# Shift of V in three chained transfers, and empty rows copied from two finished blocks

## The edit

The shift of V becomes three transfers a slot: the first 32 rows (128 KB), then the low half of the columns of the other 96 rows (192 KB), then the high half (192 KB). The first is issued as soon as the transfers of the slot before have landed and the product that read the old V2 is done, each of the others when the one ahead has landed; the low half needs only the first half of V. The first two empty blocks are written as before, in slot 0. Each later pair is one copy of these two within the outer memory, in 16 pieces, issued when the slot's shift and the copy of the slot before have landed.

```diff
@@ SP's program
                 for u in range(SLOTS):
                     t, l = u % TILES, u // (B * TILES)
+                    wait(sp, pv_full, u - TILES + 1)
+                    wait(sp, v2_high, 16 * u)
+                    if t:
+                        sp.dma_start(V2[0:WIN, t, :], V[P - WIN:P, t - 1, :]).then_inc(v2_wrap, 16)
+                        sp.wait_ge(v2_wrap, 16 * wraps(u))
+                    sp.wait_ge(v_done, 2 * u + 1)
+                    sp.dma_start(V2[WIN:P, t, 0:512], V[0:P - WIN, t, 0:512]).then_inc(v2_low, 16)
                     sp.wait_ge(v_done, 2 * u + 2)
-                    wait(sp, pv_full, u - TILES + 1)
-                    sp.dma_start(V2[WIN:P, t, :], V[0:P - WIN, t, :]).then_inc(v2_in[t], 16)
-                    if t:
-                        sp.dma_start(V2[0:WIN, t, :], V[P - WIN:P, t - 1, :]).then_inc(v2_in[t], 16)
+                    sp.wait_ge(v2_low, 16 * (u + 1))
+                    sp.dma_start(V2[WIN:P, t, 512:INNER], V[0:P - WIN, t, 512:INNER]).then_inc(v2_high, 16)
...
-                    for i in range(2 * u, min(2 * u + 2, REGION)):
-                        sp.dma_start(sorted_h[i * P:(i + 1) * P, :], const_h[:, C_EMPTY:C_EMPTY + ROW]).then_inc(emptied, 16)
+                    if u == 0:
+                        for i in range(2):
+                            sp.dma_start(sorted_h[i * P:(i + 1) * P, :], const_h[:, C_EMPTY:C_EMPTY + ROW]).then_inc(empty_in, 16)
+                    elif 2 * u < REGION:
+                        n = min(2, REGION - 2 * u)
+                        sp.wait_ge(empty_in, 32)
+                        sp.wait_ge(v2_high, 16 * (u + 1))
+                        wait(sp, emptied, 16 * (u - 1))
+                        sp.dma_start(sorted_h[2 * u * P:(2 * u + n) * P, :].rearrange("(a b) d -> a (b d)", a=16),
+                                     sorted_h[0:n * P, :].rearrange("(a b) d -> a (b d)", a=16)).then_inc(emptied, 16)
@@ ACT, before it overwrites a tile of V
-                            act.wait_ge(v2_in[t + 1], shifted(u - TILES + 1))
+                            act.wait_ge(v2_wrap, 16 * wraps(u - TILES + 1))
@@ PE, before the product with V2 and V
-                    pe.wait_ge(v2_in[t], shifted(u))
+                    pe.wait_ge(v2_high, 16 * (u + 1))
```

More of the change, by code:

```diff
@@ L686, in windowed_layers @@
                  "mv_done", "ve_done", "rstd_done", "xn_done", "norm_t_full", "norm_t_done", "up_full", "gelu_done",
-                 "hid_done", "down_full", "xs_done", "leave_full", "leave_done", "emptied",
+                 "hid_done", "down_full", "xs_done", "leave_full", "leave_done", "emptied", "empty_in", "v2_wrap", "v2_low", "v2_high",
                  "f_in", "f_x_done", "f_st_done", "f_stats", "f_ve_done", "f_rstd", "f_normed", "fw_full", "fw_done", "fc_full", "fc_done", "fz_full", "fz_done", "fk_full", "fk_done", "fq_full",
@@ L693, in windowed_layers @@
          back_full, back_done, st_done, mv_done, ve_done, rstd_done, xn_done, norm_t_full, norm_t_done, up_full, gelu_done,
-         hid_done, down_full, xs_done, leave_full, leave_done, emptied,
+         hid_done, down_full, xs_done, leave_full, leave_done, emptied, empty_in, v2_wrap, v2_low, v2_high,
          f_in, f_x_done, f_st_done, f_stats, f_ve_done, f_rstd, f_normed, fw_full, fw_done, fc_full, fc_done, fz_full, fz_done, fk_full, fk_done, fq_full,
          fq_done, fs_full, fs_done, f_top_done, f_pick_done, f_pickf_done, f_one_done, fn_full, fn_done, f_mks_done, f_pres_done, f_mk0_done, f_mkp_done, f_set, f_own_set, f_mkd_done) = [m.sem(n) for n in names]
-        v2_in = [m.sem(f"v2_in{t}") for t in range(TILES)]
         ident = const[:, C_IDENT:C_IDENT + P]
@@ L709, in weights, with wraps @@
             return wts[:, at:at + n]
-        def shifted(u):
-            return 16 * (2 if u % TILES else 1) * (u // TILES + 1)
+        def wraps(u):
+            return u // TILES * (TILES - 1) + u % TILES
         def chunk(c):
@@ L766, in _ @@
                         sp.dma_start(front.cb, ctx_h.rearrange("b j d -> j b d")).then_inc(f_in, 16)
-                    for i in range(2 * u, min(2 * u + 2, REGION)):
-                        sp.dma_start(sorted_h[i * P:(i + 1) * P, :], const_h[:, C_EMPTY:C_EMPTY + ROW]).then_inc(emptied, 16)
+                    if u == 0:
[8 more added lines that the diff above has]
+                                     sorted_h[0:n * P, :].rearrange("(a b) d -> a (b d)", a=16)).then_inc(emptied, 16)
                 sp.wait_ge(w_in, (LAYERS - 1) * NW * 16)
-                sp.wait_ge(emptied, 16 * REGION)
-                for u in range(SLOTS - TILES, SLOTS):
-                    sp.wait_ge(v2_in[u % TILES], shifted(u))
+                sp.wait_ge(emptied, 16 * ((REGION - 1) // 2))
+                sp.wait_ge(v2_high, 16 * SLOTS)
             @block.gpsimd
```

## The program it belongs to

```python
def local_attention(q, k, v):          # w = 32
    bq, bk, bv = (t.reshape(b, h, nw, w, d) for t in (q, k, v))
    def look(t):                       # the window before, and the window itself
        p = jnp.pad(t, ((0, 0), (0, 0), (1, 0), (0, 0), (0, 0)))
        return jnp.concatenate([p[:, :, :nw], p[:, :, 1:]], axis=3)
    bk2, bv2 = look(bk), look(bv)
    sim = jnp.einsum('bhwie,bhwje->bhwij', bq, bk2) * QK_SCALE
    sim = jnp.where(mask, -jnp.finfo(sim.dtype).max, sim)
    out = jnp.einsum('bhwij,bhwje->bhwie', jax.nn.softmax(sim, -1), bv2)
    return out.reshape(b, h, n, d)

for i in range(DEPTH):                 # 6 layers
    x = attn_layer(shift_tokens(x), Wqkv[i], q_scale[i], k_scale[i], Wo[i]) + x
    x = ffn_layer(shift_tokens(x), ln_g[i], ln_b[i], W1[i], b1[i], W2[i], b2[i]) + x
...
eid = jnp.argmax(x @ centroids.T, axis=-1)      # the mixture sorts rows by expert
for e in range(E):
    h = jax.nn.relu(xln @ w1[e] + b1[e])
    ffn = ffn + onehot[:, e:e + 1] * (h @ w2[e] + b2[e])
out = x + alpha * ffn
```

## Baseline

| what | before |
|---|---|
| time, median of 3 runs (lowest to highest) | 2112.59 us (2109.35 to 2116.34) |
| time of the profiled execution | 2104.53 us |
| its span | 2102.7 us |
| PE busy | 1873.9 us, 89% |
| DVE, POOL, ACT busy | 1440.2 us 68%, 1438.6 us 68%, 1136.5 us 54% |
| shift of V, all but the first 32 rows | 96 transfers of 384 KB, 3.5 us to landing (median) |
| shift of V, first 32 rows | 72 transfers of 128 KB, 3.4 us to landing |
| empty rows | 135 transfers of 129 KB |
| data moved by the issued transfers (queue q1) | 65234 packets, 91.72 MB |
| instructions moved (queue q8) | 262 packets, 4.29 MB |

### Profiler output for the unedited kernel

The page is one execution under the profiler, slowest core; times in us unless marked ns, Lnnn a source line. Parts: engine busy times, 40 slices in busy tenths (PEclk is TensorE's granted clock), DMA queues, the critical chain, the costliest instruction groups (busy, mean ns, idle before and its releaser), DMA issues. The chain is left out here.

```text
span 2102.7 us, 78687 instructions
## 1 busy us (share of the span) xinstructions
PE 1873.9 (89%) x32837; PEld 1315.5 (63%) x32837; DVE 1440.2 (68%) x2605; ACT 1136.5 (54%) x2379; POOL 1438.6 (68%) x1838
## 2 busy tenths in 40 slices
PE   4679899999998899999999989999999999789958
PEld 3536666666666666666666666666666676556648
DVE  2367677777776677776677766778787787445446
ACT  1146565566565556655565655566656665434425
POOL 1168788777787677787778877788787788412334
PEclk9879999999999999999999999999999999989969
DMA  2021221111311112111112111121110111020002
GB/s 95 0 47 50 69 74 45 44 40 45 98 50 34 45 45 92 51 45 45 45 48 95 46 40 37 33 80 41 28 34 25 30 44 30 12 93 1 21 31 69
DMA packets 67090, 99.91 MB, mean 48 GB/s; under 512 B 15367, under 2 KB 51608, under 8 KB 65970
## 3 DMA queue, kind: packets, MB, share of 16 engines
q1 hardware_dynamic: 65234, 91.72, 15.1%
q0 software_dynamic: 1504, 3.17, 0.4%
HBM read 44.50 MB, written 21.45 MB: 31 GB/s over the span
## 5 line engine op out<-in xcount | busy, mean ns | idle before, releaser
L1264 PE MATMUL b_bank_proj<-layer_weights,b_stream_t 128*128 128x512 f32 x1152 | 627.3, 644 | 23.1 <-DVE b_plain_moved L1060 18.9
L1060 DVE TENSOR_TENSOR b_plain_moved<-b_bank_proj,b_rope 128x1024 f32<-128x1024 f32 x384 | 468.8, 1221 | 242.6 <-ACT b_squares L894 211.5
L803 POOL TENSOR_TENSOR b_rotated<-b_plain_moved 128x1024 f32<-128x1024 f32 x192 | 452.8, 2358 | 54.0 <-DVE b_plain_moved L1060 40.1
L818 POOL TENSOR_TENSOR b_rotated<-b_rotated,b_inv_norm 128x1024 f32<-128x1024 f32 x192 | 365.5, 1904 | 15.3
L894 ACT ACTIVATE b_squares<-b_bank_proj 128x512 f32<-128x512 f32 x384 | 229.6, 598 | 122.1 <-PE b_bank_proj L1264 119.5
L823 POOL TENSOR_TENSOR b_probs<-b_probs,b_inv_sum 128x512 f32<-128x512 f32 x192 | 200.6, 1045 | 108.6 <-DVE b_inv_sum L1081 108.6
L1272 PEld LDWEIGHTS b_bank_shared<-const_tables,b_rotated 128*128 128x128 f32 x1536 | 193.3, 148 | 113.9 <-issue 107.6
L1264 PEld LDWEIGHTS b_bank_proj<-layer_weights,b_stream_t 128*128 128x128 f32 x1152 | 190.5, 198 | 111.1 <-issue 60.7
L1066 DVE TENSOR_REDUCE b_norm<-b_squares 128x16 f32<-128x1024 f32 x192 | 232.1, 1209 | 1.0 <-issue 0.2
L1272 PE MATMUL b_bank_shared<-const_tables,b_rotated 128*128 128x128 f32 x1536 | 217.6, 285 | 2.6 <-POOL b_rotated L818 2.0
L931 ACT ACTIVATE b_attended_t<-b_bank_shared 128x512 f32<-128x512 f32 x192 | 109.5, 596 | 201.4 <-PE b_bank_shared L1326 201.4
(11 more groups left out here) (346 smaller groups left out, 2956.4 us busy)
## 6 DMA issues: line engine op xcount, KB each, us to landing
b_v_shifted<-b_v SPq DMA_DIRECT2D x96, 384.0 KB, 3.5
sorted_rows<-constants SPq DMA_DIRECT2D x135, 129.0 KB
layer_weights<-L_ffn_Wqkv SPq DMA_DIRECT2D x6, 1536.0 KB
b_v_shifted<-b_v SPq DMA_DIRECT2D x72, 128.0 KB, 3.4
layer_weights<-L_ffn_Wo SPq DMA_DIRECT2D x6, 512.0 KB
c_sorted_in<-sorted_rows SPq DMA_DIRECT2D x23, 129.0 KB, 2.0
layer_weights<-L_ffn_w SPq DMA_DIRECT2D x8, 256.0 KB, 5.8
c_w<-L_ffn_w SPq DMA_DIRECT2D x8, 256.0 KB, 5.8
```

The lines of the kernel that those rows point to most:

```text
L803: nc.gpsimd.tensor_tensor(out=turned[:, k, :], in0=pm[:, k, 0, :], in1=pm[:, k, 1, :], op=ALU.add).then_inc(add_done, 1)
L818: nc.gpsimd.tensor_tensor(out=tk, in0=tk, in1=repeat_last(rn[:, k, :], DH), op=ALU.mult).then_inc(rope_done, 1)
L1060: nc.vector.tensor_tensor(to, src.to_broadcast(shape), tab.to_broadcast(shape), ALU.mult).then_inc(mul_done, 1)
L1264: nc.tensor.matmul(out, xs[:, b, t * P:(t + 1) * P], w, start=True, stop=True).then_inc(proj_full, 1)
```

## Timing with the edit

The kernel now needs 2.8% less time.

| what | before | after |
|---|---|---|
| time, median (lowest to highest) | 2113.41 us (2109.35 to 2116.34), 4 runs | 2051.12 us (2046.71 to 2066.18), 4 runs |
| span of the profiled execution | 2102.7 us | 2047.1 us |
| PE busy | 1873.9 us | 1850.1 us |
| PE's gaps (span less busy) | 228.8 us | 197.0 us |
| stops of PE at the product with V | 70.0 us in 38 | 39.4 us in 33 |

The ratio of the times is 0.9719, 95% interval 0.9666 to 0.9772: faster by 2.8%. The 55.6 us between the two spans split into 31.8 us fewer gaps of PE and 23.8 us less busy time for the same 32837 matmuls. (L1326, L1297 and L1338 of before are L1335, L1306 and L1347 after.)

A forecast was written before the change was run, and what follows sets the result against it. The prediction took PE to bound the layers; 38 us from shorter stops at the product with V and 20 us from the clock made 58 us, giving 2055 us, 8 times in 10 between 2018 and 2098 us.

The forecast's parts named there:

- What stops PE: Small matmuls with V: PE's DMA-fetched instructions stand behind a burst of some 770 KB of shift and empty rows.
- The term of the stops: At the product with V (L1326): 38 stops fall from 1.84 us to 0.85 us each, gaining 38 us.
- the floor: 0.85 us, the mean stop inside the scores, taken as what each stop at the product with V falls to.
- The count of 38: All 38 stops at the product with V (L1326), 70.0 us in sum, were taken to shorten.
- The term of the clock: PE's granted clock: of some 56 us lost to its lack, 20 us come back with the longest stops gone.
- a third: Share of the clock's some 56 us lack taken as regained, with only the longest stops gone: 20 us.
- The strongest way to the other side: Early low half doubles scores' stops (24 us more), L1326's stops stay, about 2135 us; chance of slower 0.06.
- The sum: Whole kernel: 38 us from stops at the product and 20 us from the clock, together 58 us.
- The cross-check: After the last empty rows, idle 5.2% against 7.3%, clock 0.02 higher: 24 to 46 us for empty rows alone.
- The pieces: Within the strongest way to the other side: copies' large pieces hold single DMA engines longer, so stops at L1326 stay.

## Afterwards

### Why the prediction was right in its time, and where a term was off

The main cause of the 2.8% is this: PE stops in the middle of its 128 small matmuls with V for its own next instructions, which come by DMA in packets of 16.4 KB, and the packet begins late, so that the stop is long, when the burst of transfers that shifts V is under way at that moment. Before, the stops there came to 70.0 us in 38; after, to 39.4 us in 33. That it is the coincidence was shown by issuing the same transfers, unchanged, only after the product had ended: the stops fell to 42.6 us and the time to 0.9813 of before.

- **What stops PE.** The prediction read the stops as PE's instructions, which come by DMA, standing behind the burst. The traces bear it out. PE's 67146 instructions (matmuls, weight loads and waits) come in 262 packets, 4.29 MB: 256 instructions to a packet. Of the 71 stops of PE before that no semaphore released, 66 stand a multiple of 256 instructions apart, to within one. Each of the 32 stops after a product's first matmul ended 1.2 to 1.6 us after such a packet had landed, and so did each of the 27 in the kernel after. Where the program of PE had one wait more in each slot, the stop in the sixth slot stood three matmuls earlier, with 52 of 64 done in place of 55. The Trainium skill, page "Runtime: NRT & Kernel Launch", section "Instruction fetch mechanics", says that instructions are refilled in 16 KiB blocks over a DMA queue of the sequencer's own, and that crossing a block is mostly hidden. The block agrees with the 16.4 KB here; that it is hidden does not hold for these dense small matmuls, where the 30 stops in the middle of the product averaged 1.21 us even with the burst moved away, and the measurement decides.
- **What makes a stop long.** The 27 stops of the kernel after stand at the same matmuls in the kernel before; there the packet began 1.01 us later before than after on average, counted from the product's start, and the stop was 0.89 us longer. With the burst moved behind the product the packet began 1.00 us earlier than before, in 28 stops shared. The packet itself took no longer before (1.04 us on average, 1.20 us after), so it was put off, not slowed. When PE asked for a packet, and what holds its start back, a queue or a busy DMA engine, the traces do not tell.
- **The term of the stops, off in size.** The prediction took 0.85 us, the mean stop inside the scores, as what a stop at the product falls to, and 38 us as gain. It fell from 1.84 to 1.19 us, and the gain was 30.6 us. The step that failed is the floor: with the burst moved away altogether the stops still averaged 1.18 us, so the change already reached it. There a packet took 1.08 us on average and PE went on 1.42 us after it, 2.5 us in all, while the product's 128 matmuls run in some 2.1 us without a stop; a packet that begins with the product comes too late for a block that starts inside it, even with no data beside it. The count of 38 was off too: six stops, 6.3 us before and after, stand ahead of the product's first matmul and were left as they were.
- **The term of the clock.** The prediction took 20 us. The share of the missing clock that it rests on, a third, had no row behind it. PE's busy time for the same 32837 matmuls fell by 23.8 us, which is what the rise of the mean granted clock from 0.946 to 0.958 gives on 1873.9 us; behind the stop of 2.62 us the granted clock was 0.50, behind that of 0.97 us it was 1.00.
- **The scores.** The strongest way to the other side was that the earlier low half doubles the stops inside the scores. They grew from 23.7 to 26.4 us, in sum 2.7 us.
- **The sum.** Predicted 38 + 20 = 58 us. Measured in the profiled executions 30.6 + 23.8 - 2.7 = 51.7 us of 55.6 us; the other 3.9 us are small gaps elsewhere. That the sum came out this near is in part luck: the stops of both kinds gave 10 us less than was counted, the clock and the small gaps 8 us more. The median fell by 62 us, to 2051.12 us, against 2055 us predicted.
- **The cross-check, wrong.** The prediction credited the empty rows alone with 24 to 46 us, since PE ran with fewer gaps and a higher clock once the last of them was written. With the new form of the empty rows alone the time was 0.9995 of before (0.9956 to 1.0034), though they were still written in the same slots. With the shift alone in three chained transfers it was 0.9819. So the gain hangs on the shift; a difference between two stretches of one run was no measure of one cause in them. What else sets those stretches apart was not tested.
- **The pieces.** That the copy's large pieces hold single DMA engines and keep the stops long did not show: with the rows written from the constant after the shift the time was 0.9752 of before, with the copy 0.9719, and the intervals overlap.

Neither chaining nor the early start is needed for itself. Three transfers without waits between them gave 41.6 us of stops at the product and 0.9678 of the time before; three chained ones, all begun only when V was complete, 47.4 us and 0.9776. What they share is less data at the product: in the 4 us around its start the data queue moved 390 and 226 kB on average, 327 kB in the changed kernel and 617 kB before. With the copied empty rows alone it was 516 kB, and the stops stayed at 67.8 us. Which of these kernels is fastest stays open: the interval without waits overlaps that of the changed kernel.

### What to carry to other kernels

A gap inside a run of equal small matmuls, with no releaser, that stands at the same instruction in variants with the same program for that engine, is worth setting against the times at which transfers are issued: the engine may owe it to traffic that none of its semaphores names. The packets of the instruction queue in a narrow window around the gap show whether it waits for its own program. Moving the burst by one wait, without changing a byte of it, is a cheap test, and then the transfer can be split, begun earlier or drawn out, whichever the data allow. Look at what the burst meets in its new place: here the moved one met the scores and gave 13.6 us back there.

### What the runs showed of the hardware

- PE's instructions come in packets of 16.4 KB, 256 instructions each, and a stop in the middle of the product ended 1.2 to 1.6 us after one had landed, in every kernel run here (27 to 33 stops in each). Beside a burst of data the packet began some 1 us later and took no longer.
- Stops of PE without a releaser stay when no transfer is issued near them: 42.6 us in 36 at the product, with the burst moved behind it, the longest 2.1 us.
- A stop is paid twice. In the 1.90 us behind the stop of 2.62 us PE ran 11 matmuls at a granted clock of 0.50, behind that of 0.97 us 18 at 1.00; over the run PE's busy time fell by 23.8 us with no matmul fewer.
- Loads of a layer's weights moved in front of the scores made stops of 1.75 to 2.89 us there, five times, one for each layer loaded, although the same loads were in the kernel before, where no stop at the scores exceeded 1.61 us.
- Form counted for little: 128-row writes of 129 KB and copies in 16 large pieces left 0.9752 and 0.9719 of the time before, with intervals that overlap.
